# Graph attention heads on one core: leaky step moved to ScalarE and VectorE, weights to a DMA, next factor to ScalarE

## The chip, the cores and the metric

The kernel runs on one core of a Trainium2 chip. The metric is the time of one execution on the device in microseconds. Three executions of the kernel before took 2590.36, 2590.71 and 2590.79 us; the median is 2590.71.

## The reference

Four graph layers follow one another, each with a layer norm and a ReLU ahead and a residual behind. The change lies in the third, an attention over a graph of N = 1024 nodes for 8 batch elements. Eight heads with 128 hidden channels each are followed by an output attention with 64:

```
def gat_layer(x, graph, W, b):
    h = x @ W
    s = jnp.einsum('bnd,bmd->bnm', h, h) * graph
    s = jnp.where(s == 0.0, NEG_INF, s)
    a = jax.nn.softmax(s, axis=2)
    return jnp.einsum('bnm,bmd->bnd', a, h) + b
heads = jax.vmap(lambda W, b: gat_layer(flow_x, graph, W, b))(Wh, bh)
cat = jnp.moveaxis(heads, 0, 2).reshape(B, N, H * D)
x = jax.nn.leaky_relu(cat, negative_slope=0.01)
out = gat_layer(x, graph, W_out, b_out)
return jax.nn.leaky_relu(out, negative_slope=0.01)
```

The graph is a dense 1024x1024 matrix, mostly zeros, with row-normalised entries.

## The kernel before, in words

`heads(proj)` runs 64 passes, one for each pair of batch element and head, eight heads of one batch element in a row. A pass has eight steps j of 128 rows each. In a step TensorE makes the scores (L1109), VectorE multiplies them by the graph (`multiply`, L1139), finds their zeros (`find_zeros`, L1144: 1e16 where a score is zero) and masks (`mask`, L1149: adds that and takes the row's minimum). ScalarE takes the exponentials (L1162), TensorE transposes them (`turn`, L1119), ScalarE copies the transposes (`keep_turned`, L1172), and TensorE multiplies them with the values (`mix_values`, L1129), in two halves of 512 rows per pass.

The engines are in different passes and steps at one time; the order on each is written out by hand, with semaphores between. On VectorE the masks are one step behind the multiplications: in the step for j it does multiply j, mask j - 1, find_zeros j, for j from 4 to 11, where 8 to 11 are steps 0 to 3 of the next pass. `normalise` (L1490) divides a finished half by its row sums ahead of j = 4 and 8, `low_v` (L1482) stands behind j = 5, `invert` (L1157) behind j = 7 and 11.

What becomes of a finished half is worked on in the pass after it. TensorE multiplies it with the head's weights into one PSUM tile, `misc` (`head_out`, L1257), ScalarE adds the bias and makes the leaky step's two terms (`add_bias`, L1364 and L1366): 0.01 (x + b) into `cat`, and 0.99 max(x + b, 0) into `positive`. GpSimd adds the second to `cat` (`leaky`, L1424). When both halves are done, TensorE projects `cat` with the output weights (`project`, L1264), ScalarE copies the result (`keep_part`, L1372), and GpSimd adds it to the batch element's sum (L1454). The tile `misc` is used in a fixed order, counted by `misc_ok` and `misc_used`; `base` and `late` give a use its number.

GpSimd's order within a pass is: wait for `keep_part` of the pass before, copy this head's weights, its two bias columns and its output weights from `w_heads` to `w_now` (L1452), add the kept part (L1454), wait for the next factor's use and copy the factor of the head after next, `m_now` (L1457), then the two leaky steps. `m_now` is what `make_v` (L1249 to L1251) multiplies the keys with; ScalarE's `v_part` (L1357) reads the product.

In SyncE's queue `spread` sends a half's reciprocal sums to memory and back, laid out along the rows (L1272, L1275), twice a pass.

Of the eight passes of a batch element the fifth and sixth (heads 4 and 5, "turning") also transpose the next batch element's input (`turn_x`, `split_x`, `low_x`). There the two `head_out` come later (j = 8 on TensorE, around its `turn` 5) and the projection last. In the sixth, GpSimd stages the input after next (`stage_x`, L1428 and L1429) between its two leaky steps. The other six passes are called looped here, of which the last two stand behind the turning pair.

## Time and profile before

| | |
|---|---|
| median of 3 runs | 2590.71 us |
| the profiled execution | 2591.62 us |
| its span | 2589.8 us |
| PE busy | 2380.8 us, 92% |
| DVE busy | 2210.5 us, 85% |
| ACT busy | 1855.2 us, 72% |
| POOL busy | 691.4 us, 27% |
| granted TensorE clock over the span | 0.974 |

PE is TensorE, PEld its weight loads, DVE is VectorE, ACT ScalarE, POOL GpSimd, SP SyncE. The span runs from the first to the last instruction of the profiled execution; its own time is 1.8 us longer, and durations are compared within it. The heads fill the stretch from about 440 to 2174 us. Busy times include what an instruction waits inside itself, for a port, say; waits for semaphores are idle time. Matmuls are pipelined, and their ends are modelled.

### The profile page before, as it was taken

The page shows a single profiled execution, that of the slowest core. Times are in us where ns is not written, and L with a number is a line of the kernel's source. Part 1 is how long each engine was busy: PE and PEld are TensorE (multiplying, and loading weights), DVE is VectorE, ACT ScalarE, POOL GpSimd, SP SyncE. Part 2 cuts the span into 40 slices and gives each one's busy share as a digit, 9 for nine tenths or more (in the row PEclk, how much of TensorE's full clock was granted, in tenths as well). Part 3 has the DMA queues.
Part 4 walks back from the last instruction along what each step waited for, and adds up shares of the span by engine and source line. Part 5 has one row for each costly group of instructions (what it writes and reads, how often), then busy time and mean ns, then how long its engine had stood idle before and what let it go on. Part 6 is the DMA issues. An engine that isn't in the chain of part 4 may idle for free. (4 is left out here: it accounts for less than half of the span.)

```text
span 2589.8 us, 46889 instructions
## 1 busy us (share of the span) xinstructions
PE 2380.8 (92%) x14471; PEld 1511.9 (58%) x14471; DVE 2210.5 (85%) x3335; ACT 1855.2 (72%) x3479; POOL 691.4 (27%) x674
## 2 busy tenths in 40 slices
PE   4989976999999999999999999999999997999399
PEld 3779965555555555555555555555555553555277
DVE  5337747999999999999999999999999996999622
ACT  4436643887887888888888788778888875888453
POOL 1027832222122222222221222312222232454300
PEclk9989987999999999999999999999999998999799
DMA  4022100010110111110110110011101101000001
GB/s 117 0 41 50 42 9 25 17 21 21 20 22 19 22 21 21 22 21 17 22 22 21 22 22 21 17 22 21 21 22 22 21 18 45 1 0 0 0 1 33
DMA packets 93741, 58.38 MB, mean 23 GB/s; under 512 B 73448, under 2 KB 74992, under 8 KB 93424
## 3 DMA queue, kind: packets, MB, share of 16 engines
q1 hardware_dynamic: 93552, 56.06, 10.1%
q8 instruction: 94, 1.54, 0.3%
q14 instruction: 95, 0.78, 0.1%
HBM read 44.24 MB, written 4.46 MB: 19 GB/s over the span
## 5 line engine op out<-in xcount | busy, mean ns | idle before, releaser
L1119 PEld LDWEIGHTS turnedh<-ident,scoreh 128*128 128x128 f32 x4096 | 455.3, 141 | 322.7 <-issue 204.3
L1162 ACT ACTIVATE scoreh<-scoreh,lowh 128x1024 f32<-128x1024 f32 x514 | 595.7, 1159 | 64.3 <-DVE lowh L1149 64.3
L1149 DVE CUSTOM_DVE_ANT_0 scoreh<-scoreh,zeroh 128x1024 f32<-128x1024 f32 x515 | 635.5, 1234 | 0.0
L1139 DVE TENSOR_TENSOR scoreh<-s_psh,adjs 128x1024 f32<-128x1024 f32 x516 | 624.6, 1211 | 11.3 <-PE s_psh L1109 11.3
L1172 ACT ACTIVATE prob_th<-turnedh 128x512 f32<-128x512 f32 x1024 | 555.7, 599 | 66.5 <-PE turnedh L1119 66.2
L1119 PE MATMUL turnedh<-ident,scoreh 128*128 128x128 f32 x4096 | 548.6, 277 | 7.2 <-issue 3.8
L1129 PE MATMUL o_psh<-prob_th,valuesh 128*64 128x512 f32 x2064 | 499.6, 605 | 2.1 <-DVE o_norm L1490 2.1
L1424 POOL TENSOR_TENSOR cat<-cat,positive 128x512 f32<-128x512 f32 x130 | 186.1, 1431 | 835.4 <-ACT positive L1366 835.4
L1144 DVE TENSOR_SCALAR zeroh<-scoreh 128x1024 f32<-128x1024 f32 x516 | 400.1, 775 | 0.0
L1109 PE MATMUL s_psh<-v_hh,xx_hh 64*128 64x512 f32 x1032 | 234.8, 451 | 4.3 <-DVE scoreh L1139 1.8
L1129 PEld LDWEIGHTS o_psh<-prob_th,valuesh 128*64 128x64 f32 x2064 | 125.5, 136 | 193.4 <-issue 192.1
L1109 PE MATMUL s_psh<-v_hh,xx_lh 64*128 64x512 f32 x1032 | 204.3, 392 | 0.0
L1109 PE MATMUL s_psh<-v_lh,xx_hh 64*128 64x512 f32 x1032 | 204.0, 391 | 0.0
L1257 PE MATMUL misch<-o_norm,w_now 128*128 128x512 f32 x260 | 146.0, 643 | 35.0 <-DVE v_lh L1482 16.9
L1364 ACT ACTIVATE cat<-misch,w_now 128x512 f32<-128x512 f32 x130 | 89.4, 688 | 108.3 <-PE misch L1257 106.9
L1109 PEld LDWEIGHTS s_psh<-v_hh,xx_hh 64*128 64x128 f32 x1032 | 97.1, 184 | 68.9 <-issue 41.2
L1452 POOL COPY w_now<-w_heads 128x194 f32 (+1 forms) x64 | 50.8, 794 | 284.1 <-ACT part L1372 284.1
L811 ACT ACTIVATE w_rows<-prod,emb_t 128x128 f32<-128x128 f32 x256 | 73.2, 369 | 74.2 <-issue 53.9
L1457 POOL CAST m_now<-m_pair 128x256 fp32r (+1 forms) x64 | 68.1, 1065 | 194.1 <-PE misch L1251 194.1
L1109 PEld LDWEIGHTS s_psh<-v_lh,xx_hh 64*128 64x128 f32 x1032 | 97.4, 185 | 23.5
L397 PE MATMUL turned<-ident,rows 128*128 128x128 f32 x320 | 48.8, 308 | 65.8 <-ACT rows L436 65.8
L1162 ACT ACTIVATION_READ_ACCUMULATOR scoreh<-scoreh,lowh 128x1 f32 x514 | 105.8, 206 | 0.0
(227 smaller groups left out, 3929.5 us busy)
## 6 DMA issues: line engine op xcount, KB each, us to landing
rinv_rows<-rinv_line SPq DMA_DIRECT2D x128, 256.0 KB, 4.0
node_a<-y SPq DMA_DIRECT2D x21, 256.0 KB, 3.5
adjs<-in_adj SPq DMA_DIRECT2D x8, 512.0 KB, 7.0
res<-in_x SPq DMA_DIRECT2D x8, 256.0 KB, 5.0
res_kept<-res SPq DMA_DIRECT2D x8, 256.0 KB, 2.0
rinv_line<-rinvh SPq DMA_DIRECT2D x128, 2.0 KB, 1.4
res_again<-res_kept SPq DMA_DIRECT2D x1, 2048.0 KB, 8.0
out<-res_again SPq DMA_DIRECT2D x8, 256.0 KB, 2.6
```

Source lines behind the costliest of these rows:

```text
L811: ins = nc.scalar.activation(scaled[:, pair % 2, half, d - DV], late[half][:, :, d - DV], ACT.Copy, scale=emb_t[:, t % 2, dd:dd + 1])
L1109: ins = nc.tensor.matmul(self.s_ps[j % 2][:, half * HN:(half + 1) * HN], x[rows, xx, js], v[rows, slot], start=(n == 0), stop=(n == 2))
L1119: ins = nc.tensor.transpose(self.turned[k][:, m * P:(m + 1) * P], self.score[:, j % 4, c:c + P], ident[:])
L1129: ins = nc.tensor.matmul(self.o_ps[(m % 2) * C:(m % 2 + 1) * C, :], self.values[:, slot, m, :], self.prob_t[:, half, m, :], start=(m < 2), ...
L1139: nc.vector.tensor_tensor(self.score[:, j % 4, :], self.s_ps[j % 2][:], adjs[:, j, :], ALU.mult)\
L1144: nc.vector.tensor_scalar(self.zero[:, j % 2, :], self.score[:, j % 4, :], 0.0, -NEG_INF, ALU.is_equal, ALU.mult).then_inc(self.zero_ok, 1)
L1149: nc.vector.tensor_tensor_reduce(self.score[:, j % 4, :], self.score[:, j % 4, :], self.zero[:, j % 2, :], 1.0, 3.0e38, ALU.add, ALU.min, ...
L1162: nc.scalar.activation(self.score[:, j % 4, :], self.score[:, j % 4, :], ACT.Exp, scale=-1.0, bias=self.low[:, slot, j:j + 1], accum_out=s ...
L1172: nc.scalar.activation(self.prob_t[:, j // 4, 4 * k:4 * k + 4, (j % 4) * P:(j % 4 + 1) * P], self.turned[k][:].rearrange("p (m n) -> p m n ...
L1257: nc.tensor.matmul(misc[:], w_now[:, slot, 0:HID], o_norm[:, half], start=True, stop=True)\
L1364: nc.scalar.activation(cat[:, halves(half)], misc[:], ACT.Identity, bias=w_now[:, slot, HID:HID + 1], scale=SLOPE)
L1424: nc.gpsimd.tensor_tensor(cat[:, halves(half)], cat[:, halves(half)], positive[:], ALU.add)\
```

## The change

The leaky step is now max(0.01 y, y) with y = x + b. ScalarE's one copy per half writes y into `cat`, and VectorE makes the step in place with one scalar_tensor_tensor, behind j = 7 and j = 9, in the turning passes behind j = 9 and j = 10. The two bias columns become one, and the tile `positive` goes. `w_now` is filled by a DMA in SyncE's queue, ahead of the pass's two spreads, and the factor copy is made by ScalarE behind `v_part`. On GpSimd there remain the sum of the parts and the staging of the input.

```
-        w_heads = sb("w_heads", [P, H, HID + 2 + O])
+        w_heads = sb("w_heads", [P, H, HID + 1 + O])
...
-                    pe.wait_ge(w_ok, p + 1)
+                    pe.wait_ge(w_ok, 16 * p + 1)
...
-                    with sp.Fori(0, PASSES // 2) as i:
-                        for s in range(2):
-                            p = 2 * i + s
-                            for half in range(2):
-                                spread(sp, s, half, 2 * p + half + 1, 2 * p + half + 1, p + 1)
+                    sp.wait_ge(w_ok, 1)
+                    with sp.Fori(0, B) as b:
+                        for i, turning in pairs(sp):
+                            for s in range(2):
+                                p = H * b + 2 * i + s
+                                at = base(b, i, s, turning)
+                                wait_apart(sp, misc_used, at + 1)
+                                sp.dma_start(w_now[:, s], w_heads[:, (2 * i + s) % H, :]).then_inc(w_ok, 16)
+                                for half in range(2):
+                                    spread(sp, s, half, 2 * p + half + 1, 2 * p + half + 1, p + 1)
...
 def add_bias(a, slot, p, use, half):
-                    if half:
-                        a.wait_ge(cat_ok, 2 * p + 1)
                     a.wait_ge(misc_ok, use + 1)
-                    nc.scalar.activation(cat[:, halves(half)], misc[:], ACT.Identity, bias=w_now[:, slot, HID:HID + 1],
-                                         scale=SLOPE)
-                    nc.scalar.activation(positive[:], misc[:], ACT.Relu, bias=w_now[:, slot, HID + 1:HID + 2],
-                                         scale=1.0 - SLOPE).then_inc(misc_used, 1)
+                    nc.scalar.activation(cat[:, halves(half)], misc[:], ACT.Identity, bias=w_now[:, slot, HID:HID + 1])\
+                        .then_inc(misc_used, 1)
...
                                         v_part(a, at + V, 1 - s)
+                                        nc.scalar.activation(m_now[:], m_pair[:, (2 * i + s + 2) % H], ACT.Copy)\
+                                            .then_inc(m_ok, 1)
...
                                 wait_apart(pool, misc_used, at + 1)
-                                nc.gpsimd.tensor_copy(w_now[:, s], w_heads[:, (2 * i + s) % H, :]).then_inc(w_ok, 1)
-                                slot = (H * b + 2 * i + s + H - 2) // H
                                 nc.gpsimd.tensor_tensor(proj[:, slot, :], proj[:, slot, :], part[:], ALU.add)\
                                     .then_inc(proj_ok, 1)
-                                wait_apart(pool, misc_ok, at + V + 1)
-                                nc.gpsimd.tensor_copy(m_now[:], m_pair[:, (2 * i + s + 2) % H]).then_inc(m_ok, 1)
-                                leaky(pool, at + late(CAT[0], turning), 0)
                                 if turning and s:
                                     wait_apart(pool, misc_ok, at + V + 2)
                                     stage_x((b + 2) % B)
-                                leaky(pool, at + late(CAT[1], turning), 1)
...
+                def leaky(v, use, half):
+
+                    v.wait_ge(misc_used, use + 2)
+                    y = cat[:, halves(half)]
+                    nc.vector.scalar_tensor_tensor(out=y, in0=y, scalar=SLOPE, in1=y, op0=ALU.mult,
+                                                   op1=ALU.max).then_inc(cat_ok, 1)
...
+                                    if j in ((9, 10) if turning else (7, 9)):
+                                        half = int(j > 7 + 2 * turning)
+                                        leaky(v, base(b, i, s, turning) + late(CAT[half], turning), half)
                                     if j in (7, 11):
                                         att.invert(v, s, j // 8, T * p + 4 * (j // 8) + 4)
```

## Rows read from the trace of the kernel before

**Rows 1.** Busy time by engine, length, then PE, PEld, DVE, ACT, POOL, clock, DMA.
```profile
900.00:1200.00 300.00, 293.92 (x1779) 166.57 (x1780) 296.67 (x426) 245.87 (x449) 68.42 (x59) 1.00 0.11 21
```

**Rows 2.** Costliest groups of the page: count, busy us, mean ns, idle before, releaser.
```profile
L1149 DVE CUSTOM_DVE_ANT_0 scoreh<-scoreh,zeroh 128x1024 f32<-128x1024 f32 x515 | 635.5, 1234 | 0.0
L1139 DVE TENSOR_TENSOR scoreh<-s_psh,adjs 128x1024 f32<-128x1024 f32 x516 | 624.6, 1211 | 11.3 <-PE s_psh L1109 11.3
...
L1424 POOL TENSOR_TENSOR cat<-cat,positive 128x512 f32<-128x512 f32 x130 | 186.1, 1431 | 835.4 <-ACT positive L1366 835.4
L1144 DVE TENSOR_SCALAR zeroh<-scoreh 128x1024 f32<-128x1024 f32 x516 | 400.1, 775 | 0.0
```

**Rows 3.** Zero searches and masks by line: least, median and longest ns.
```profile
L1144 DVE TENSOR_SCALAR zeroh<-scoreh x516: 676/682/1928, 445.2 to 2158.6; 128x1024 f32<-128x1024 f32 x172
...
L1149 DVE CUSTOM_DVE_ANT_0 scoreh<-scoreh,zeroh x515: 1202/1208/1756, 448.2 to 2157.5; 128x1024 f32<-128x1024 f32 x172
```

**Rows 4.** VectorE in a looped pass, in order of time: start, duration, [idle before].
```profile
921.01 0.65 DVE L1490 TENSOR_TENSOR o_norm<-o_psh,rinv_rows 128x512 f32<-128x512 f32 x1
...
926.74 0.68 DVE L1144 TENSOR_SCALAR zeroh<-scoreh 128x1024 f32<-128x1024 f32 x1
927.63 1.23 DVE L1139 TENSOR_TENSOR scoreh<-s_psh,adjs 128x1024 f32<-128x1024 f32 x1 [0.21 <-PE s_psh L1109]
...
929.91 0.69 DVE L1144 TENSOR_SCALAR zeroh<-scoreh 128x1024 f32<-128x1024 f32 x1
...
931.65 1.48 DVE L1149 CUSTOM_DVE_ANT_0 scoreh<-scoreh,zeroh 128x1024 f32<-128x1024 f32 x1
```

**Rows 5.** The other engines in the same pass, in order of time.
```profile
921.79 1.12 PE L1257 MATMUL misch<-o_norm,w_now 128*128 128x512 f32 x2
...
928.21 1.08 PE L1264 MATMUL misch<-cat,w_now 128*64 128x512 f32 x4
...
929.34 0.60 ACT L1372 ACTIVATE part<-misch 128x512 f32<-128x512 f32 x1 [0.84 <-PE misch L1264]
...
930.15 0.65 POOL L1452 COPY w_now<-w_heads 128x194 f32 x1 [4.47 <-ACT part L1372]
...
930.76 1.27 POOL L1454 TENSOR_TENSOR proj<-proj,part 128x512 f32 x1
```

**Rows 6.** A leaky step of GpSimd in a turning pass, and VectorE beside it.
```profile
1001.90 1.47 POOL L1424 TENSOR_TENSOR cat<-cat,positive 128x512 f32<-128x512 f32 x1 [13.60 <-ACT positive L1366]
...
1002.13 1.78 DVE L1144 TENSOR_SCALAR zeroh<-scoreh 128x1024 f32<-128x1024 f32 x1
```

**Rows 7.** Three close starts of GpSimd and VectorE, the last two in the output attention.
```profile
2155.72 0.69 DVE L1144 TENSOR_SCALAR zeroh<-scoreh 128x1024 f32<-128x1024 f32 x1
...
2155.82 1.72 POOL L1465 TENSOR_TENSOR proj<-proj,part 128x512 f32<-128x512 f32 x1 [4.33 <-ACT part L1372]
...
2261.60 0.74 POOL L1582 TENSOR_TENSOR proj<-slope,above 128x256 f32 x1 [0.32 <-POOL above L1579]
2261.65 1.77 DVE L1149 CUSTOM_DVE_ANT_0 scoreo<-scoreo,zeroo 128x1024 f32<-128x1024 f32 x1
...
2310.80 2.28 POOL L1578 TENSOR_SCALAR slope<-y 128x256 f32<-128x256 f32 x1 [0.16 <-POOL y L1575]
2310.82 1.21 DVE L1149 CUSTOM_DVE_ANT_0 scoreo<-scoreo,zeroo 128x1024 f32<-128x1024 f32 x1
```

**Rows 8.** VectorE's operations of this kind, 128x512, by line: least, median, longest ns.
```profile
L668 DVE SCALAR_TENSOR_TENSOR act<-act,stat x16: 691/692/1424, 215.2 to 429.2; 128x512 f32<-128x512 f32 x16
...
L1482 DVE SCALAR_TENSOR_TENSOR v_lh<-misch,v_hh x65: 672/677/691, 441.5 to 2140.4; 128x512 fp32r<-128x512 f32 x65
```

**Rows 9.** ScalarE: a 128x512 copy by line; the copy behind the exponentials in time.
```profile
L1409 ACT ACTIVATE valuesh<-act 128x512 f32 x64 | 41.0, 640 | 0.0
...
913.36 1.09 ACT L1172 ACTIVATE prob_th<-turnedh 128x512 f32<-128x512 f32 x2 [0.63 <-PE turnedh L1119]
```

**Rows 10.** SyncE's last issue of a pass.
```profile
935.39 0.32 SPq L1275 DMA_DIRECT2D rinv_rows<-rinv_line  x1
```

More of the change, by code:

```diff
@@ L236, in _ @@
                         sp.dma_start(w_heads[k * C:(k + 1) * C, :, 0:HID], wh.rearrange("h c d -> c h d")).then_inc(loaded, 16)
-                    sp.dma_start(w_heads[:, :, HID + 2:], w_out.rearrange("(h d) o -> d h o", d=P)).then_inc(loaded, 16)
+                    sp.dma_start(w_heads[:, :, HID + 1:], w_out.rearrange("(h d) o -> d h o", d=P)).then_inc(loaded, 16)
                     sp.dma_start(b_proj[:], b_out.partition_broadcast(P)).then_inc(loaded, 16)
@@ L278, in _ @@
                     a.wait_ge(pe_done, 2)
-                    nc.scalar.activation(w_heads[:, :, HID], pb[:, 0:H], ACT.Copy, scale=SLOPE)
-                    nc.scalar.activation(w_heads[:, :, HID + 1], pb[:, 0:H], ACT.Copy, scale=1.0 - SLOPE)\
-                        .then_inc(act_done, 1)
+                    nc.scalar.activation(w_heads[:, :, HID], pb[:, 0:H], ACT.Copy).then_inc(act_done, 1)
                     a.wait_ge(pe_done, 3)
@@ L1191, in heads @@
                 m_now = sb("m_now", [P, 2, P], F32R, ctx=ctx)
-                w_now = sb("w_now", [P, 2, HID + 2 + O], ctx=ctx)
+                w_now = sb("w_now", [P, 2, HID + 1 + O], ctx=ctx)
                 cat = sb("cat", [P, N], ctx=ctx)
@@ L1196, in heads @@
                 rinv_line = nc.dram_tensor("rinv_line", (2, HN), F32, kind="Internal").ap()
-                positive = sb("positive", [P, HN], ctx=ctx)
                 part = sb("part", [P, HN], ctx=ctx)
@@ L1279, in _ @@
                     sp.wait_ge(att.start_ok, 5)
-                    with sp.Fori(0, PASSES // 2) as i:
-                        for s in range(2):
-                            p = 2 * i + s
-                            for half in range(2):
-                                spread(sp, s, half, 2 * p + half + 1, 2 * p + half + 1, p + 1)
+                    sp.wait_ge(w_ok, 1)
[8 more added lines that the diff above has]
+                                    spread(sp, s, half, 2 * p + half + 1, 2 * p + half + 1, p + 1)
                     for half in range(2):
                         sp.wait_ge(rows_ok[half], 16 * PASSES + 1)
+                    sp.wait_ge(w_ok, 16 * PASSES + 1)
                 @block.tensor
@@ L1319, in head_pair @@
                                 elif not turning and q == 3:
-                                    project(pe, p, at + PROJ, w_now[:, 1 - s, HID + 2:])
+                                    project(pe, p, at + PROJ, w_now[:, 1 - s, HID + 1:])
                                 elif not turning:
@@ L1333, in head_pair @@
                                 elif turning and q == 3:
-                                    project(pe, p, at + late(PROJ, turning), w_now[:, 1 - s, HID + 2:])
+                                    project(pe, p, at + late(PROJ, turning), w_now[:, 1 - s, HID + 1:])
                     with pe.Fori(0, B // 2) as pair:
@@ L1346, in _ @@
                         head_out(pe, 1, p, at + half, half)
-                    project(pe, p, at + 2, w_now[:, 1, HID + 2:])
+                    project(pe, p, at + 2, w_now[:, 1, HID + 1:])
                 def split_x(a, slot, k):
@@ L1418, in _ @@
                     keep_part(a, p, at + 2)
-                def leaky(pool, use, half):
-                    wait_apart(pool, misc_used, use + 2)
-                    nc.gpsimd.tensor_tensor(cat[:, halves(half)], cat[:, halves(half)], positive[:], ALU.add)\
-                        .then_inc(cat_ok, 1)
                 def stage_x(b):
@@ L1465, in _ @@
                     nc.gpsimd.tensor_tensor(proj[:, B, :], proj[:, B, :], part[:], ALU.add).then_inc(proj_ok, 1)
-                    for half in range(2):
-                        leaky(pool, at + half, half)
                     pool.wait_ge(misc_used, at + 4)
@@ L1529, in _ @@
                         normalise(v, p, half)
+                        leaky(v, 3 + PER_BATCH * B + half, half)
         def output_attention(proj):
```

1 line of the change is left out of this document (added).

## Prediction, made before the result was known

> **What bounds the kernel now.** The page's busy shares come first, then the stretches, then one looped pass in order of time. In 300 us in the middle of the heads VectorE is busy 296.67 us, TensorE 293.92, ScalarE 245.87, GpSimd 68.42, at full TensorE clock [rows 1]. The two first are both nearly full, so the next view asks which of them waits for the other. VectorE's 516 multiplications (L1139) had 11.3 us of idle time ahead of them, all of it for TensorE's scores; its masks (L1149) and zero searches (L1144) none [rows 2]. In a looped pass that wait is 0.21 us, once, ahead of the multiplication at 927.63 [rows 4]. TensorE in turn starts the second product with a head's weights at 921.79, 0.13 us after VectorE's o_norm ended (921.01 + 0.65) [rows 4, 5]. So the pass is a loop through VectorE in which TensorE has about as little to spare. What is added to VectorE shows in the time, less the few tenths for which it waits.
>
> But VectorE's busy time is not all work. A zero search takes 682 ns in the median and 775 in the mean, a mask 1208 and 1234 [rows 2, 3]. The long ones stand beside GpSimd: an L1424 that runs from 1001.90 to 1003.37 makes the zero search that starts at 1002.13 last 1.78 us [rows 6], and the mask at 931.65 lasts 1.48 while GpSimd's L1454 is at work [rows 4, 5]. I call this a stall. All stalls of the heads together: 516 x (775 - 682) = 48.0 us in L1144 and 515 x (1234 - 1208) = 13.4 us in L1149, 61.4 us.
>
> **The change, part by part.**
>
> *The leaky step.* ScalarE loses one of two copies per half (it is not the bound: no gain counted). GpSimd loses 130 additions L1424. VectorE gains 130 operations of 128x512 in place, both inputs in SBUF. The trace has no such operation alone; the nearest are two of the same kind and size: L668, all in SBUF, 692 ns, and L1482, one input in PSUM, 677 ns [rows 8]. Consecutive VectorE instructions overlap by some 0.07 us (the multiplication at 927.63 with 1.23 and a mask with 1.21 take 2.28 us up to the start of the zero search at 929.91 [rows 4]), so one costs its engine 0.61 us; bounds 0.35 (half a zero search's 682 ns, if it ran at that operation's rate) and 0.69. 130 x 0.61 = 79.3 us added to VectorE.
>
> *What VectorE gets back.* First the wait for scores: in a looped pass the second leaky step stands just where VectorE waited (behind the zero search of 926.74, ahead of the multiplication of 927.63), so 11.3 us of idle time are filled. Then the stalls. GpSimd's L1424, L1452 and L1457 go, and with them what they caused. L1454 stays, but at another moment. If no stall were left, the sum is 79.3 - 61.4 - 11.3 = +6.6 us.
>
> *Where L1454 now falls.* This decides most of the size. L1454 now follows keep_part (L1372) without the copy of w_now ahead of it. In the clock of the looped pass [rows 4, 5]: TensorE's chain from the o_norm of 921.01 to the projection at 928.21 has nothing new ahead of it, since the second leaky step ends at 926.74 + 0.61 + 0.69 = 928.04, and 0.13 more makes 928.17. So keep_part still runs from 929.34 to 929.94. GpSimd's first instruction came 0.21 after that; L1454 needs a little more address arithmetic, I take 0.25: it comes at 930.19. VectorE's multiplication moves from 927.63 to 926.74 + 0.61 + 0.61 = 927.96 and the zero search behind it from 929.91 to 930.24. GpSimd is thus 0.05 us ahead of a zero search, within a mask. Who wins then can be read from three close starts [rows 7]. GpSimd 0.05 ahead of a mask (2261.60 against 2261.65): the mask took 1.77. GpSimd 0.02 ahead (2310.80): the mask took 1.21 and GpSimd waited. GpSimd 0.10 behind a zero search (2155.82 against 2155.72): the zero search took 0.69, GpSimd 1.72 in place of 1.27, and VectorE lost nothing. Here it is a coin toss, which can fall differently in passes whose address arithmetic differs. The price of a lost toss is that of [rows 6]: 1.78 - 0.68 = 1.10 us, against 0.27 for the mask of 931.65 before.
>
> In the two of eight passes per batch element whose projection is issued in the turning pair, the second leaky step comes one multiplication later, and TensorE's projection must wait for it. From its start: 0.69 to its end, 0.13 to the projection, 1.13 to keep_part, 0.60 for that, 0.25: 2.80 us; VectorE reaches the zero search after 0.61 + 2.28 = 2.89. GpSimd is 0.09 ahead: stall. So 2 stalls per batch element are likely and 6 are tosses. I take 4 of 8: 4 x 8 batch elements x 1.10 = 35.2 us; bounds 0 and 70.4.
>
> The Trainium skill (SBUF — State Buffer, "Who interferes with whom") says that VectorE and GpSimd share a port pair that the first to issue holds for its whole instruction. In [rows 6] that instruction ended 1.24 us after the zero search's start, and the stall is 1.10; by the rule 32 stalls would cost 4.5 us more, and the time would be 2641.
>
> *The staging of the next input* (two GpSimd copies per batch element) now follows its own wait and not a leaky step, and can meet a mask: between none and two stalls of 1.10 per batch element, 0 to 17.6 us; I take 0.5 per element, nearer to none since most of such a copy can run beside a multiplication: 4 us.
>
> *The factor copy on ScalarE.* 64 copies of 128x256, between 0.3 and 0.64 us (half of, and all of, the 640 ns of a 128x512 copy, L1409), each ahead of the exponentials; the copy behind them waited 0.63 us for TensorE (913.36) [rows 9]. I take 0.37 us, hidden there; without that cover it is 64 x 0.37 = 24 us on ScalarE, which is idle 54 of 300 us.
>
> *The weights by DMA.* SyncE issues 64 more transfers, each behind keep_part of the pass before. In SyncE's order it stands behind the second spread of that pass, whose last issue is at 935.39, some 5.5 us after that wait is over [rows 10, 5], and ahead of the first spread of the next pass, whose reciprocal stands just ahead of the o_norm one pass after 921.01, at some 946.7. The weights are used a pass later, 25 us on. Nothing waits: 0. Were a transfer late, TensorE's product with it would wait, in every pass.
>
> *Waits.* On VectorE the leaky step waits for ScalarE's copy, with the next multiplication behind it. If the copy follows its product (921.79) as keep_part follows the projection, 1.13 us behind its start and 0.6 to 0.7 long, it ends at 923.6, against 927.35 where the leaky step starts: 3.7 us of slack.
>
> **The sum.** +6.6 + 4 + 35.2 = +45.8 us on the profiled execution's 2591.62 (span 2589.8 and 1.8 around it): 2637.4. The median of the runs, 2590.71, is 0.91 below that execution: **2636 us**, 1.8% slower. A run tells a change from none at about 0.2%, 5 us.
>
> **Rivals.**
> 1. *All tosses lost.* 8 stalls per batch element: 6.6 + 4 + 70.4, 2672; with two tosses won, 2654. For it: GpSimd comes within the mask by my numbers. Against: 0.05 us is the edge, and a longer address arithmetic puts it behind.
> 2. *Few or no stalls,* at most two per batch element: 2597 (6.6 alone) to 2619 (6.6 + 4 + 17.6). For it: L1465 at 2155.82, the one time L1454's twin stood without the copy ahead of it, came behind the zero search and cost VectorE nothing. Against: there no leaky step stood ahead and the registers were constant.
> 3. *Faster: a cheap leaky step.* If the in-place operation, both of whose inputs are one tile, ran at the zero search's rate, it would cost 0.35 us: 130 x 0.35 = 45.5 us against 72.7 given back, -27 us, 2564 without stalls, 2588 with two per batch element. It decides from 72.7 / 130 = 0.56 us downwards. Against it L668 at 692 ns, whose rate is that of the mask.
> 4. *No change: TensorE is the bound* and hides VectorE's growth, 2586 to 2596. For it 293.92 of 300 us busy; against it VectorE's 3 us of idle time in the same stretch.
>
> **Chances.** Forecast 0.42: three to five stalls per batch element, 2624 (6.6 + 26.4, no staging stall) to 2649 (6.6 + 8 + 44); rival 1 0.23; rival 2 0.21; rival 3 0.07; rival 4 0.07. The range reaches from rival 2's lower end into rival 1: 2598 to 2664, which leaves out rival 3, rival 4 and the case of eight stalls, some 0.2. The forecast's own range is 2624 to 2649. Slower by over 0.2%: 0.42 + 0.23 + 0.18 (rival 2 without its lowest end) = 0.83; within 0.2%: 0.03 of rival 2 and 0.06 of rival 4, 0.09; faster: 0.08.
>
> **What would show it.** VectorE's new group: 130 operations near 0.68 us, with no idle time for ScalarE ahead of them. L1139's idle time for scores near zero. L1144's mean: 682 without stalls, 682 + 32 x 1100 / 516 = 750 with four per batch element; its longest still about 1.78. In a looped pass, L1454 either starts just ahead of a zero search of 1.78 us or just behind one of 0.69 and then lasts 1.7. The time from one multiplication of the same place to the next pass's: 25.69 now, 26.2 without a stall, 27.3 with one. I would be wrong if VectorE showed idle time for scores or for weights, if the leaky step took much less than 0.6, or if L1454 met the multiplications instead.

## The result, and the profile after

The changed kernel takes **2622.71 us** (median of 4 runs, 2621.16 to 2625.21); the kernel before, beside it, 2590.75 (2590.36 to 2592.78). The ratio is 1.0118, with a 95% interval of 1.0105 to 1.0132: 32 us slower, 1.2%. The forecast was 2636 in a range of 2598 to 2664; the time lies within the range, and 1.3 us below the forecast's own part of it, which began at 2624. The profiled execution took 2622.91, with a span of 2621.1 us against 2589.8 before.

The same stretch as in [rows 1], 300 us in the middle of the heads (length, then PE, PEld, DVE, ACT, POOL, clock, DMA share, GB/s):

```profile
900.00:1200.00 300.00, 287.33 (x1738) 162.68 (x1737) 298.13 (x441) 234.06 (x428) 21.04 (x13) 1.00 0.11 24
```

GpSimd has gone from 68.42 us busy to 21.04, ScalarE from 245.87 to 234.06, TensorE from 293.92 to 287.33, at the same clock. VectorE, which had 3.3 us free, now has 1.9. The work came off the engines with time to spare and went to the one without.

VectorE's groups on the page after, which answer to [rows 2] (L1137 was L1139, L1147 was L1149, L1142 was L1144), and the one instruction that GpSimd has left in a pass, the sum of parts (L1454 before):

```profile
L1137 DVE TENSOR_TENSOR scoreh<-s_psh,adjs 128x1024 f32<-128x1024 f32 x516 | 627.1, 1215 | 1.9 <-PE s_psh L1107 1.7
L1147 DVE CUSTOM_DVE_ANT_0 scoreh<-scoreh,zeroh 128x1024 f32<-128x1024 f32 x515 | 625.5, 1215 | 0.0
...
L1142 DVE TENSOR_SCALAR zeroh<-scoreh 128x1024 f32<-128x1024 f32 x516 | 381.7, 740 | 0.0
L1449 POOL TENSOR_TENSOR proj<-proj,part 128x512 f32 x64 | 102.8, 1607 | 1531.8 <-ACT part L1371 1531.8
```

The new group, from VectorE's groups by line:

```profile
L1479 DVE SCALAR_TENSOR_TENSOR cat<-cat 128x512 f32<-128x512 f32 x130 | 88.9, 684 | 9.3 <-ACT cat L1365 9.3
```

Its 9.3 us of idle time are those of the last two operations, behind the loop (7.31 and 1.96 us); in the loop VectorE never waits for ScalarE's copy. The idle time for scores fell from 11.3 us to 1.9, and the masks from 1234 ns to 1215. But zero searches, forecast at 750 in the mean, are still at 740: the sum holds up 23 of the 516.

Two of the stalls and two passes without one, VectorE's zero search beside GpSimd's sum in order of time (start, duration, and idle time before):

```profile
1019.88 1.92 POOL L1449 TENSOR_TENSOR proj<-proj,part 128x512 f32 x1 [28.33 <-ACT part L1371]
1019.94 0.69 DVE L1142 TENSOR_SCALAR zeroh<-scoreh 128x1024 f32<-128x1024 f32 x1
...
1047.61 1.30 POOL L1449 TENSOR_TENSOR proj<-proj,part 128x512 f32 x1 [16.05 <-ACT part L1371]
1047.68 1.78 DVE L1142 TENSOR_SCALAR zeroh<-scoreh 128x1024 f32<-128x1024 f32 x1
...
1072.04 1.28 POOL L1449 TENSOR_TENSOR proj<-proj,part 128x512 f32 x1 [23.13 <-ACT part L1371]
1072.06 1.81 DVE L1142 TENSOR_SCALAR zeroh<-scoreh 128x1024 f32<-128x1024 f32 x1
...
1099.34 0.69 DVE L1142 TENSOR_SCALAR zeroh<-scoreh 128x1024 f32<-128x1024 f32 x1
1099.50 1.67 POOL L1449 TENSOR_TENSOR proj<-proj,part 128x512 f32 x1 [26.18 <-ACT part L1371]
```

At 1047.61 and 1072.04 the sum has the ports, the shared pair of which the prediction speaks: it takes 1.28 to 1.30, and the zero search 1.1 us more than 0.69. At 1099.50 the zero search has them and the sum waits inside itself: 1.67. The sum's group mean of 1607 ns, against the 1.27 us of [rows 5], is this waiting, which costs nothing. I call each such meeting a toss, and give the eight sums of a batch element their place, 0 to 7, in the order of the loop; those of places 5 and 6 follow the projections issued in the turning pair. Place 5, at 1019.88, is the odd one: recorded 0.06 us ahead, and yet the loser. In places 5 and 6 the sum meets the zero search of step 11, in the other six that of step 10.

In a looped pass, the second leaky step and the start of the multiplication behind it, from pass to pass:

```profile
934.51 0.69 DVE L1479 SCALAR_TENSOR_TENSOR cat<-cat 128x512 f32<-128x512 f32 x1
935.12 1.22 DVE L1137 TENSOR_TENSOR scoreh<-s_psh,adjs 128x1024 f32<-128x1024 f32 x1
...
961.27 1.22 DVE L1137 TENSOR_TENSOR scoreh<-s_psh,adjs 128x1024 f32<-128x1024 f32 x1
...
1069.78 1.21 DVE L1137 TENSOR_TENSOR scoreh<-s_psh,adjs 128x1024 f32<-128x1024 f32 x1
...
1097.06 1.22 DVE L1137 TENSOR_TENSOR scoreh<-s_psh,adjs 128x1024 f32<-128x1024 f32 x1
```

From 935.12 to 961.27 it is 26.15, a pass without a stall; from 1069.78 to 1097.06, with the stall of 1072.06 in it, 27.28. All the experiments can be read by this distance. The table has it for every kernel, in us, worked out from the starts of the same 64 multiplications in each trace, as the median over the eight batch elements. A column is named by the place of the sum that falls in it; 0 is the way over the loop's end.

| kernel | 1 | 2 | 3 | 4 | 5 | 6 | 7 | 0 | median run |
|---|---|---|---|---|---|---|---|---|---|
| before | 25.70 | 25.69 | 25.69 | 28.81 | 29.00 | 25.36 | 25.70 | 27.15 | 2590.7 |
| after | 27.27 | 26.16 | 26.16 | 26.75 | 27.73 | 27.87 | 27.28 | 27.94 | 2622.7 |
| e1 sum behind the zero search | 26.16 | 26.16 | 26.16 | 26.75 | 27.73 | 26.76 | 26.16 | 27.87 | 2599.3 |
| e2 sum in the mask | 27.25 | 27.25 | 27.25 | 27.84 | 27.73 | 26.76 | 27.26 | 27.91 | 2643.7 |
| e7 sum a little later | 26.16 | 26.16 | 26.16 | 26.75 | 27.73 | 26.76 | 26.16 | 27.89 | 2598.8 |
| e3 leaky step alone | 26.49 | 26.49 | 26.49 | 27.08 | 27.72 | 27.09 | 26.49 | 28.17 | 2617.8 |
| e6 leaky step of one column | 25.59 | 25.60 | 25.59 | 26.71 | 27.19 | 25.45 | 25.59 | 27.11 | 2556.7 |
| e4 moves alone | 25.60 | 25.59 | 25.58 | 28.45 | 29.77 | 26.33 | 25.59 | 27.05 | 2600.0 |
| e5 moves, GpSimd held back | 25.58 | 25.58 | 25.58 | 26.69 | 29.43 | 25.45 | 25.59 | 26.99 | 2571.7 |
| e8 and the staging too | 25.59 | 25.58 | 25.58 | 26.69 | 27.42 | 25.60 | 25.59 | 27.01 | 2561.0 |
| e9 held back, no moves | 25.70 | 25.70 | 25.70 | 27.06 | 28.33 | 25.79 | 25.69 | 27.10 | 2578.5 |
| e10 leaky step shared out | 25.59 | 25.58 | 25.58 | 26.85 | 28.78 | 26.91 | 25.58 | 27.03 | 2582.7 |
| e11 e10, two tiles | 25.59 | 25.58 | 25.58 | 26.84 | 27.96 | 25.84 | 25.60 | 27.21 | 2567.2 |
| e12 e8, two tiles | 25.59 | 25.58 | 25.58 | 26.68 | 27.43 | 25.59 | 25.60 | 27.18 | 2558.3 |

Before and after differ by 4.05 us per batch element in these medians, 32.4 for eight, which is the measured difference. Of the 32 us, the experiments have to tell how much is the leaky step and how much the sum's new moment.

### The profile page after: what moved, and what is told of

It reads as the page before. It is cut to its first block and busy times, and to the rows that moved or that the text cites. A ratio compares the mean times of both kernels' runs of the same rounds, so it can differ in the third digit from the quotient of the medians.

```text
span 2621.1 us, 46756 instructions
## 1 busy us (share of the span) xinstructions
PE 2383.6 (91%) x14471; PEld 1514.0 (58%) x14471; DVE 2250.4 (86%) x3465; ACT 1816.5 (69%) x3412; POOL 413.6 (16%) x416
## 5 line engine op out<-in xcount | busy, mean ns | idle before, releaser
L1137 DVE TENSOR_TENSOR scoreh<-s_psh,adjs 128x1024 f32<-128x1024 f32 x516 | 627.1, 1215 | 1.9 <-PE s_psh L1107 1.7
L1147 DVE CUSTOM_DVE_ANT_0 scoreh<-scoreh,zeroh 128x1024 f32<-128x1024 f32 x515 | 625.5, 1215 | 0.0
L1142 DVE TENSOR_SCALAR zeroh<-scoreh 128x1024 f32<-128x1024 f32 x516 | 381.7, 740 | 0.0
L1449 POOL TENSOR_TENSOR proj<-proj,part 128x512 f32 x64 | 102.8, 1607 | 1531.8 <-ACT part L1371 1531.8
L1254 PEld LDWEIGHTS misch<-o_norm,w_now 128*128 128x128 f32 x260 | 38.7, 188 | 132.2 <-issue 64.5
L1107 PEld LDWEIGHTS s_psh<-v_hh,xx_lh 64*128 64x128 f32 x1032 | 98.1, 187 | 11.5
L469 DVE TENSOR_TENSOR cols_l<-turned,cols_h 128x512 fp32r<-128x512 f32 x80 | 52.0, 687 | 59.8 <-ACT cols_h L442 59.6
```

The lines of the kernel that those rows point to most:

```text
L1107: ins = nc.tensor.matmul(self.s_ps[j % 2][:, half * HN:(half + 1) * HN], x[rows, xx, js], v[rows, slot], start=(n == 0), stop=(n == 2))
L1137: nc.vector.tensor_tensor(self.score[:, j % 4, :], self.s_ps[j % 2][:], adjs[:, j, :], ALU.mult)\
L1142: nc.vector.tensor_scalar(self.zero[:, j % 2, :], self.score[:, j % 4, :], 0.0, -NEG_INF, ALU.is_equal, ALU.mult).then_inc(self.zero_ok, 1)
L1147: nc.vector.tensor_tensor_reduce(self.score[:, j % 4, :], self.score[:, j % 4, :], self.zero[:, j % 2, :], 1.0, 3.0e38, ALU.add, ALU.min, ...
L1254: nc.tensor.matmul(misc[:], w_now[:, slot, 0:HID], o_norm[:, half], start=True, stop=True)\
L1449: nc.gpsimd.tensor_tensor(proj[:, slot, :], proj[:, slot, :], part[:], ALU.add)\
```

## The experiments

### Is it the stalls of the sum? (e1, e2, e7)

e1 holds the sum back until the zero search of step 11 is over; e2 only until the multiplication of step 11 is, so that it falls into the mask ahead of that zero search; e7 only delays it by two waits that are already fulfilled. All three are the changed kernel with a line ahead of the sum:

```diff
                                 wait_apart(pool, misc_used, at + 1)
+                                wait_apart(pool, att.zero_ok, T * p + 4)    # e1
+                                wait_apart(pool, att.s_used, T * p + 6)     # e2
+                                wait_apart(pool, misc_used, at + 1)         # e7, twice
                                 nc.gpsimd.tensor_tensor(proj[:, slot, :], proj[:, slot, :], part[:], ALU.add)
```

> The changed kernel, with GpSimd's sum (L1449) held back until VectorE's zero search of step 11 is over, so that it runs beside the division and a multiplication, which did not meet it in the trace. Theory (VectorE's added 79 us less the stalls given back, plus 23 new stalls of zero searches by the sum): the 23 stalls of 1.1 us go, 25 us, 2597 us, 6 above before; the zero searches' mean 682 ns; pass to pass 26.16, in the pass behind the turning pair 26.8 in place of 27.87. Rival (the added time is in the moved weights and factor, the stalls only fill time that would be spent waiting): 2620 to 2623, the stalls gone and as much idle time in their place.

Measured: 2599.31 us (2597.24 to 2600.71), ratio to before 1.0028 (1.0016 to 1.0039). The stalls in the loop are gone, and the zero search's group shows it:

```profile
L1142 DVE TENSOR_SCALAR zeroh<-scoreh 128x1024 f32<-128x1024 f32 x516 | 355.8, 690 | 0.0
```

The stalls cost 2622.7 - 2599.3 = 23.4 us by the medians, 2621.1 - 2595.4 = 25.7 by the two spans; 23 stalls of 1.11 make 25.5, of which one lies behind the loop and stays in e1. What is left of the change, 8.6 us, is the price of the leaky step on VectorE less what it gave back; the forecast had 6.6.

> The changed kernel, with GpSimd's sum released at the end of VectorE's multiplication of step 11, so that it comes within the mask that follows. Theory: the sum then stalls the zero search behind that mask in all passes, except perhaps the one kind in eight where it comes later and lost the toss: 56 to 64 stalls in place of 23, 36 to 45 us more, 2659 to 2668. Rival (stalls fill waiting time): 2623 to 2630.

Measured: 2643.74 us (2642.87 to 2644.35), ratio 1.0198 (1.0183 to 1.0214), 44.4 more than e1:

```profile
L1142 DVE TENSOR_SCALAR zeroh<-scoreh 128x1024 f32<-128x1024 f32 x516 | 407.4, 789 | 0.0
```

49 stalls, not 64, and 15 us less than the theory's 2659. The table says which are missing: in places 5 and 6 the sum's part comes so late that the mask is nearly over and its wait is already fulfilled; the wait then only delays the sum, to 0.06 to 0.08 us behind the zero search, and the passes are e1's 27.73 and 26.76. Nor does the stall in place 0 cost anything: 27.91 against 27.87, since VectorE waits at the loop's end anyway (its idle time ahead of o_norm falls from 12.1 us to 4.2). One more stands behind the loop, in e1 as well. The 40 others at 1.09 make 43.6 of the 44.4. So the theory's price was right and its count was not; the rival, by which stalls only fill time that would be spent waiting, falls.

> The changed kernel with two further waits, both already fulfilled, ahead of GpSimd's sum: it comes some 0.05 to 0.1 us later, and nothing else changes. Theory (a stall is decided by which of the two engines is ready first, by a few hundredths): the passes in which the sum is recorded 0.01 to 0.03 us ahead of the zero search no longer stall, those at 0.066 perhaps not either; 13 to 23 stalls fewer, 2598 to 2609. Rival (the order of the two does not decide, GpSimd gets in whenever it is there during the mask): the same 23 stalls, 2618 to 2626.

Measured: 2598.79 us (2597.47 to 2600.38), ratio 1.0027 (1.0017 to 1.0038), the same as e1. No wait for VectorE was added here, only about 0.12 us, and all 22 stalls of the loop are gone. Places 6 and 7 again, with the sum now behind:

```profile
1042.31 0.68 DVE L1142 TENSOR_SCALAR zeroh<-scoreh 128x1024 f32<-128x1024 f32 x1
1042.37 1.79 POOL L1451 TENSOR_TENSOR proj<-proj,part 128x512 f32 x1 [16.17 <-ACT part L1371]
...
1065.60 0.68 DVE L1142 TENSOR_SCALAR zeroh<-scoreh 128x1024 f32<-128x1024 f32 x1
1065.68 1.73 POOL L1451 TENSOR_TENSOR proj<-proj,part 128x512 f32 x1 [21.53 <-ACT part L1371]
```

So 24 us of the 32 hang on a tenth of a microsecond ahead of GpSimd's sum. Who is ready first decides; how far the recorded starts tell that is shown by the table of the tosses below.

### The two halves of the change (e3, e4)

e3 has the leaky step on VectorE, with the weights and the next factor copied by GpSimd as before; e4 has the two moves, with the leaky step as before. Against the changed kernel, e3 is:

```diff
...
-                                wait_apart(sp, misc_used, at + 1)
-                                sp.dma_start(w_now[:, s], w_heads[:, (2 * i + s) % H, :]).then_inc(w_ok, 16)
...
-                                        nc.scalar.activation(m_now[:], m_pair[:, (2 * i + s + 2) % H], ACT.Copy)\
-                                            .then_inc(m_ok, 1)
...
+                                nc.gpsimd.tensor_copy(w_now[:, s], w_heads[:, (2 * i + s) % H, :]).then_inc(w_ok, 1)
...
+                                wait_apart(pool, misc_ok, at + V + 1)
+                                nc.gpsimd.tensor_copy(m_now[:], m_pair[:, (2 * i + s + 2) % H]).then_inc(m_ok, 1)
```

and e4 is the same lines the other way round, in the kernel before.

> One part of the change alone: the leaky step on VectorE; the weights and the factor are still copied by GpSimd. Theory (the leaky step makes the time): 79.3 us added, 34.8 us of stalls by GpSimd's leaky step and some 10 us of idle time given back, +34, 2625 within 8 us, since the copy of the weights now comes where the sum came and the factor's stalls (10 us) stay. Rival (the moves cost): as far below the changed kernel as the moves cost, 2600 or less.

Measured: 2617.80 us (2613.57 to 2618.80), ratio 1.0100 (1.0084 to 1.0115). The leaky step alone makes the kernel 27 us slower. GpSimd's two copies and the sum stall VectorE by 0.15 to 0.19 us at a time, 107 times, 18.1 us in all:

```profile
L1142 DVE TENSOR_SCALAR zeroh<-scoreh 128x1024 f32<-128x1024 f32 x516 | 371.6, 720 | 0.0
```

That is about the 18.5 us between e3 and e1. The moves then take these small stalls away and bring 23 large ones, 23.4 us: after is 4.9 us above e3.

> The other part alone: weights by DMA and factor by ScalarE, the leaky step on ScalarE and GpSimd as before. Theory: nothing waits for the moves; the stalls by the copies (12 us) go and those of the masks by the sum (13 us) too, since the sum comes behind the zero search; but looped passes are held at about 25.6 by TensorE, so that only about 1 us per batch element is gained, 2578 to 2587. Rival (the moves cost): 2595 or more.

Measured: 2599.98 us (2597.74 to 2601.89), ratio 1.0030 (1.0018 to 1.0041): the moves alone are slower, too, where the theory had them 4 to 13 us faster. The time is one that the rival named (2595 or more), but not for its reason: no instruction waits for a moved copy. The looped passes did what the theory said, 25.58. But without the copy of the weights ahead of it the sum comes earlier, and in places 5 and 6 it now holds up a zero search for 1.09 us where copy and sum together cost it 0.14 in the kernel before:

```profile
1013.33 1.98 POOL L1461 TENSOR_TENSOR proj<-proj,part 128x512 f32 x1 [4.86 <-ACT part L1378]
...
1014.09 1.76 DVE L1144 TENSOR_SCALAR zeroh<-scoreh 128x1024 f32<-128x1024 f32 x1
```

VectorE's groups in e4, with that mean of 789:

```profile
L1149 DVE CUSTOM_DVE_ANT_0 scoreh<-scoreh,zeroh 128x1024 f32<-128x1024 f32 x515 | 630.7, 1225 | 0.0
L1139 DVE TENSOR_TENSOR scoreh<-s_psh,adjs 128x1024 f32<-128x1024 f32 x516 | 626.8, 1215 | 14.8 <-PE s_psh L1109 14.3 <-PE turnedh L1119 0.4
L1144 DVE TENSOR_SCALAR zeroh<-scoreh 128x1024 f32<-128x1024 f32 x516 | 407.2, 789 | 0.0
```

16 such stalls make 17.4 us; without them, by this sum, e4 would stand at 2582.6, within the range. The theory counted what the moves take away and not where they put what stays, which is what the prediction itself had warned of for the whole change.

### What does the leaky step cost VectorE? (e6)

e1 with the leaky step on one column of each half, the other 511 left out:

```diff
-                    y = cat[:, halves(half)]
+                    y = cat[:, half * HN:half * HN + 1]
```

> The changed kernel with the sum held behind the zero search (e1), and VectorE's leaky step done on one column of each half only, the other 511 left out: the instruction, its wait and its place stay, its length goes. Theory (the leaky step costs VectorE 0.6 us each, but below 25.58 us per looped pass TensorE holds the pass, as in e4): the six looped passes of a batch element go from 26.16 to about 25.6, the turning ones by as much, 2599 - 64 x 0.6 = 2561, so 2550 to 2568. If VectorE alone set the time: 2599 - 130 x 0.62 = 2519. Rival (the leaky step is hidden beside TensorE): 2595 to 2600.

Measured: 2556.70 us (2555.05 to 2558.17), ratio 0.9866 (0.9851 to 0.9881), 42.6 us below e1. VectorE's groups:

```profile
L1137 DVE TENSOR_TENSOR scoreh<-s_psh,adjs 128x1024 f32<-128x1024 f32 x516 | 627.0, 1215 | 17.7 <-PE s_psh L1107 16.3
...
L1480 DVE SCALAR_TENSOR_TENSOR cat<-cat 128x1 f32<-128x1 f32 x130 | 19.4, 149 | 9.3 <-ACT cat L1365 9.3
```

130 x (684 - 149) ns = 69.6 us were taken from VectorE, and the time fell by 42.6: the passes run into a floor. The looped ones stop at 25.59, as in e4, e5 and e8, and VectorE's wait for TensorE's scores rises from e1's 1.7 us to 16.3. Who waits for whom turns round between the two, as the waits within 900 to 1200 us show (us in total, times, longest), TensorE's in e1 and VectorE's in e6:

```profile
PE misch L1254 <- DVE o_norm L1487: 4.7, 9, 0.6
...
DVE scoreh L1137 <- PE s_psh L1107: 2.7, 9, 0.3
```

In e1's looped passes VectorE waits for nothing, in e6's (905 to 980 us) TensorE. So TensorE holds the looped pass at 25.58, before's 25.69 was 0.11 above that, and the leaky step makes VectorE the bound by 0.57 per looped pass.

### GpSimd keeps the leaky step, and is held back (e5, e8, e9)

If the stalls alone are GpSimd's price, the leaky step can stay there. e5 is e4, whose sum waits as in e1, and whose leaky steps in the turning pair wait for the zero searches of steps 8 and 9; in e8 the staging of the next input waits, too. e9 is the kernel before with the two waits of the leaky steps. In all three the staging also changes its place: it stood between the two leaky steps, and stands ahead of both.

```diff
-                                leaky(pool, at + late(CAT[0], turning), 0)
                                 if turning and s:
                                     wait_apart(pool, misc_ok, at + V + 2)
+                                    wait_apart(pool, att.zero_ok, T * p + 7)    # e8
                                     stage_x((b + 2) % B)
+                                if turning:
+                                    wait_apart(pool, att.zero_ok, T * p + 9)
+                                leaky(pool, at + late(CAT[0], turning), 0)
+                                if turning:
+                                    wait_apart(pool, att.zero_ok, T * p + 10)
                                 leaky(pool, at + late(CAT[1], turning), 1)
```

> The moves alone (e4), and GpSimd's instructions held back until the zero search that they would meet is over: the sum behind that of step 11, the staging behind the sum, and in the turning passes the two leaky steps behind those of steps 8 and 9. Theory (what GpSimd still costs in e4 is the stalls and nothing else): 16 stalls of the sum (17.4 us) and the 32 long stalls of the leaky steps (some 34 us) go, 2600 - 17 - 34 = 2549; looped passes stay at TensorE's 25.58, and the turning passes may find the same floor, so 2548 to 2565, faster than either kernel. Rival (VectorE only exchanges the stalls for waits on TensorE or on the later leaky steps): 2580 to 2600.

Measured: 2571.65 us (2566.86 to 2573.14), ratio 0.9916 (0.9902 to 0.9929): faster than either kernel, though 7 us above the range. All 48 stalls went; two things came in their place. The same groups of VectorE:

```profile
L1149 DVE CUSTOM_DVE_ANT_0 scoreh<-scoreh,zeroh 128x1024 f32<-128x1024 f32 x515 | 642.6, 1248 | 0.0
L1139 DVE TENSOR_TENSOR scoreh<-s_psh,adjs 128x1024 f32<-128x1024 f32 x516 | 626.6, 1214 | 22.6 <-PE s_psh L1109 22.5
...
L1144 DVE TENSOR_SCALAR zeroh<-scoreh 128x1024 f32<-128x1024 f32 x516 | 357.8, 693 | 0.0
```

407.2 - 357.8 = 49.4 us came off the zero searches; 642.6 - 630.7 = 11.9 went to the masks and 22.6 - 14.8 = 7.8 to waiting for scores. The net 29.7 is near the measured 28.3. And the staging, in its new place, now meets both a mask and a zero search. The leaky step and the staging beside VectorE:

```profile
996.35 1.27 POOL L1432 TENSOR_TENSOR cat<-cat,positive 128x512 f32<-128x512 f32 x1 [16.27 <-DVE zeroh L1144]
...
997.14 1.56 DVE L1149 CUSTOM_DVE_ANT_0 scoreh<-scoreh,zeroh 128x1024 f32<-128x1024 f32 x1
...
1013.52 1.62 DVE L1149 CUSTOM_DVE_ANT_0 scoreh<-scoreh,zeroh 128x1024 f32<-128x1024 f32 x1
1014.01 1.61 POOL L1437 COPY batch_x<-act 128x512 f32 x1
...
1015.08 1.08 DVE L1144 TENSOR_SCALAR zeroh<-scoreh 128x1024 f32<-128x1024 f32 x1
```

Started behind a zero search, GpSimd's 1.27 us run beside the multiplication and reach only 0.48 into the mask, which is 0.35 longer. A lost zero search costs three times that.

> The moves with GpSimd held back (e5), and the staging of the next input held back as well, until the zero search of step 6 is over. In e5 it cost each batch element 0.4 us in a mask and 0.4 in a zero search. Theory (these are on the path): 8 x 0.8 = 6.5 us less than e5's 2571.65, 2563 to 2568. Rival (the turning passes have waits on TensorE there that take the place): 2569 to 2574.

Measured: 2561.03 us (2560.51 to 2561.62), ratio 0.9879 (0.9864 to 0.9894), 10.6 less than e5 and 2 below the theory's range. It is more than the 6.5 of the stalls, since waiting for scores went with them:

```profile
L1139 DVE TENSOR_TENSOR scoreh<-s_psh,adjs 128x1024 f32<-128x1024 f32 x516 | 626.8, 1215 | 14.1 <-PE s_psh L1109 13.7 <-PE turnedh L1119 0.2
L1144 DVE TENSOR_SCALAR zeroh<-scoreh 128x1024 f32<-128x1024 f32 x516 | 354.7, 687 | 0.0
```

The wait for scores fell from 22.6 us to 14.1, and the table has the gain in the pass of place 5, 29.43 to 27.42. In both kernels TensorE waits in that pass for the two operations of `low_x`, 1.86 us in e5 and 1.30 in e8. In two of e5's eight batch elements that pass took 28.0 already; in the six others the multiplication that ends it waited another 1.4 us for scores. Why it can come out both ways there is open.

> The kernel before, with nothing of the change, and only GpSimd's leaky steps of the turning passes held back until the zero searches of steps 8 and 9 are over. It tells what e5's gain comes from. Theory (it is the stalls of the leaky steps, not the moved copies): the 32 stalls of 1.09 go, some of it comes back as stalled masks and waits as in e5, looped passes stay at 25.69 (0.11 above e5's, 5 us in all): 2570 to 2580. Rival (the moves are what makes e5 fast): 2584 to 2592.

Measured: 2578.52 us (2574.59 to 2579.94), ratio 0.9942 (0.9929 to 0.9956). Two waits in the kernel before and the staging put ahead of them, with nothing of the change, make it 0.6% faster. No run has the two waits without the staging's new place. On VectorE that place is a cost: in the trace before, the staging lengthened no instruction of VectorE on its own; in e9 it holds up a mask and a zero search by 0.41 us each in every batch element. The price is seen in the masks, 1262 ns against 1234 before, and the gain in the zero searches, 716 against 775:

```profile
L1149 DVE CUSTOM_DVE_ANT_0 scoreh<-scoreh,zeroh 128x1024 f32<-128x1024 f32 x515 | 649.7, 1262 | 0.0
...
L1144 DVE TENSOR_SCALAR zeroh<-scoreh 128x1024 f32<-128x1024 f32 x516 | 369.3, 716 | 0.0
```

So of e8's gain of 1.2% about half comes with e9's edit, the timing of GpSimd's leaky steps; the other half comes with the moves, the sum and the staging held back. By themselves the moves lose.

### Sharing the leaky step out (e10, e11, e12)

In the turning pair TensorE was thought to wait for the leaky step, which VectorE does in 0.68 us and GpSimd in 1.3. The traces show this wait where VectorE makes the step (6.9 us over the loop in after), but in e8's loop they show none. e10 is e8, with VectorE doing the addition in these two passes alone:

```diff
+                                if not turning:
+                                    for half in range(2):
+                                        leaky(pool, at + CAT[half], half)
...
+                                    if turning and j in (9, 10):
+                                        half = j - 9
+                                        v.wait_ge(misc_used, base(b, i, s, turning) + late(CAT[half], turning) + 2)
+                                        nc.vector.tensor_tensor(cat[:, halves(half)], cat[:, halves(half)], positive[:], ALU.add)\
+                                            .then_inc(cat_ok, 1)
```

> As e8, but in the two turning passes of a batch element VectorE does the leaky step's addition (behind the zero searches of steps 9 and 10), and GpSimd in the six others. Theory: looped passes stay at TensorE's 25.58, where GpSimd's addition costs nothing; in the turning passes, in which TensorE waits for the leaky step, VectorE's 0.6 us costs less than GpSimd's 1.3 that begins only behind a zero search: 26.7 and 27.7 as in e1 where e5 has 26.7 and 29.4, 8 x 1.5 = 12 us less than e8, 2552 to 2562. Rival (VectorE's four operations per batch element are on the path and the wait is not): 8 x 2 x 0.6 more than e8, 2572 to 2580.

Measured: 2582.69 us (2580.58 to 2586.91), ratio 0.9967 (0.9955 to 0.9979): 22 us slower than e8, and above both ranges. VectorE's, ScalarE's and TensorE's rows of a turning pass say why:

```profile
998.73 0.68 DVE L1536 TENSOR_TENSOR cat<-cat,positive 128x512 f32<-128x512 f32 x1
...
999.52 0.69 ACT L1370 ACTIVATE cat<-misch,w_now 128x512 f32<-128x512 f32 x1 [2.54 <-DVE cat L1536]
...
1001.32 1.14 PE L1119 MATMUL turnedh<-ident,scoreh 128*128 128x128 f32 x8 [1.50 <-ACT prob_th L1172]
```

`positive` is one tile for both halves, so ScalarE's second pair of copies waits until VectorE has added the first. VectorE adds only where that stands in its order, and ScalarE's next copies for TensorE stand behind the waiting one. An in-order engine was made to wait for a step late in another's order, and it passed the wait on to a third. e11 gives each half its own tile and drops that wait; e12 does the same to e8:

```diff
-                positive = sb("positive", [P, HN], ctx=ctx)
+                positive = sb("positive", [P, 2, HN], ctx=ctx)
...
-                    if half:
-                        a.wait_ge(cat_ok, 2 * p + 1)
...
```

> As e10, but ScalarE's second copies (positive) have a tile for each half, so that its second pair of copies no longer waits for VectorE's addition of the first half. Theory (in e10 that wait held ScalarE for 2.5 to 2.8 us per turning pass, and TensorE with it): the stops of 1.5 and 1.8 us that TensorE shows there go, 8 x 3 = 24 us at most; the turning passes come to those of e1 (26.75, 27.73, 26.76 in place of 26.85, 28.78, 26.91): 8 x 1.3 = 10 us less than e10's 2582.7, 2566 to 2576, behind e8. Rival (VectorE's own four operations made e10 slow): 2579 to 2585.

Measured: 2567.15 us (2566.16 to 2569.61), ratio 0.9905 (0.9889 to 0.9922), 15.5 below e10: the wait was the cause of that much, and VectorE's four operations were not what made e10 slow. Still it stands 6 us behind e8, and 9 behind e12, which has the same two tiles. TensorE now has the wait that e8 did not have (in the loop, us in total, times, longest):

```profile
PE misch L1264 <- DVE cat L1534: 7.0, 16, 0.6
```

So the sharing itself costs.

> As e8, with the same tile for each half and without that wait; all leaky steps on GpSimd. Theory (in e8 ScalarE's wait for GpSimd's first leaky step is off the path, since looped passes stand at TensorE's 25.58 and the second leaky step is held back in the turning ones anyway): 2557 to 2563. Rival (the wait costs in the turning passes): 2545 to 2556.

Measured: 2558.25 us (2557.10 to 2560.79), ratio 0.9866 (0.9850 to 0.9883). This is the fastest version that leaves nothing out, 1.3% below the kernel before; from e8 it can't be told (2.8 us in 2560, and the passes of the table are the same but for the way over the loop's end, 27.18 against 27.01).

## Why the prediction was right, and where it was not

**What bounds the kernel: right, with a limit that it did not put in numbers.** The loop goes through VectorE, and TensorE has little to spare: e6 shows how little, 25.69 against a floor of 25.58 per looped pass. Above that floor what is added to VectorE shows in the time: a looped pass takes 26.16 in e1, 0.47 more than before. Below it does not: of the 69.6 us that e6 took off, 42.6 showed.

**The leaky step: right.** 684 ns in the mean against 0.68 forecast; 0.60 from the start of one to the next instruction (934.51 to 935.12 in the trace of after is 0.61), and so 130 x 0.60 = 78 us against 79.3. Rival 3, the cheap one, needed less than 0.56.

**What VectorE gets back: nearly right.** The wait for scores gave 9.4 of the 11.3 us. GpSimd's old stalls went as forecast: in e1 the zero searches are at 690 and the masks at 1213, against medians of 682 and 1208 [rows 3], so 54.7 of the 61.4 us came back; the rest is mostly that all of them ran some 5 ns longer in that execution (medians 686 and 1214). The base, leaky step against all that, came to 8.6 us by the medians (5.6 by the spans) where 6.6 was forecast.

**The place of the sum: right. The number of stalls: too high.** The step that failed is "I take 4 of 8", and in it the two stalls called likely. The trace after has 23 stalls where 32 were taken, at 1.11 us where 1.10 was taken. This term is worth 23.4 us by e1, not 35.2. The single tosses went like this, worked out from the starts of the 64 sums and the zero searches beside them:

| place | sum ahead of the zero search, us | stalls |
|---|---|---|
| 0, 2 and 4 (without the loop's first sum) | -0.18 to -0.01 | none |
| 3 | -0.014 to 0.022 | 1 of 8, the one at 0.022 |
| 1 | -0.023 to 0.027 | 5 of 8, those at 0.023 and more |
| 7 | 0.014 to 0.031 | 8 of 8 |
| 6 | 0.063 to 0.069 | 8 of 8 |
| 5 | 0.055 to 0.078 | none |

The prediction named places 5 and 6 as likely stalls, 0.09 ahead by its clock. Both came at 0.06 to 0.08, and place 5 lost every time: 8 of 16, which is 8.8 us of the 11.8 too much. With these two counted in full, "4 of 8" leaves 2 of the 6 tosses, 16 of 48, and they gave 14. That this came so near is luck: by the prediction's clock all six were 0.05 ahead, give or take their address arithmetic; in the trace they stand between 0.18 behind and 0.03 ahead, and two places gave 13 of the 14. 23 stalls are 2.9 per batch element, at the edge between the forecast and rival 2; the time is 4 us above rival 2's upper end, and e7 shows that 0.12 us would have made rival 2 true. Rival 1 falls, as do rivals 3 and 4: TensorE's floor is real (e6), but lies below what VectorE needs. (Rival 3's 2588 is mis-added: its 2564 with two stalls per batch element and the staging's 4 us comes to 2585.)

**The staging: too high.** Taken at 4 us, it cost nothing: GpSimd waited inside its own copy. That it can cost is shown by e5, where in another place it took 0.8 us of VectorE's time per batch element, 6.5 in all, within the bounds of 0 and 17.6.

**The moves: right for the whole.** No instruction waited for the weights' DMA or the factor in any trace, and e4's looped passes are at TensorE's floor with both in place. The factor copy took ScalarE 0.41 us, where 0.37 was taken. What the moves did cost is in the term before: they set the sum's new moment.

**Together:** 8.6 + 0 + 23.4 = 32.0, where 6.6 + 4 + 35.2 = 45.8 was forecast. Of the 13.8 too much, 11.8 are the count of the stalls, 4.0 the staging, and -2.0 the base.

**Still open.** Why place 5 loses the toss with the lead with which place 6 wins it: the mask, the zero search and the sum have the same forms, and their starts lie within 0.02 us of each other in the two. And why the pass of place 5 comes out in two lengths in e5 and e9. That it takes 27.4 even in e8, where VectorE has neither its leaky step nor a long stall, is no riddle: VectorE is busy there for 27.3 us, with 1.4 us for the two operations of `low_x` and 0.7 us by which masks beside GpSimd last longer on top of the 25.3 of a looped pass.

## What to carry to other kernels

When work is taken off a shared, secondary engine, look up where its remaining instructions land in the bound engine's order: here that was worth 24 of 32 us, and e7 moved it with 0.1 us. Before handing such work to the bound engine, try holding it back until the instruction that it blocks is over; two waits behind the right zero searches and the staging put ahead of them, with no work moved to another engine, made e9 0.6% faster where the whole change is 1.2% slower. And follow every wait that a move creates to what stands behind it on the in-order engine that waits (e10).

## What the runs showed of the hardware that was not expected

A stall is shorter than what is left of the instruction that has the ports. At 1047.68 the sum had 1.23 us to go, and the zero search took 1.10 more than 0.68; in the other direction the sum of 1099.50 was left behind by a zero search that ended at 1100.03, and ran 1.14 us past it, against 1.28 to 1.30 for a sum that has the ports. In e5 the leaky step reached 0.48 into the mask, which grew by 0.35. Each time the loss is some 0.13 to 0.16 us less than the overlap; whether that much of the blocked instruction was already done or ran beside the other is not shown.

The Trainium skill (SBUF — State Buffer, "Who interferes with whom") says that the engine that issues first holds the shared pair for its whole instruction, and that the other blocks fully. The traces agree that the loser waits for the winner's end, less these 0.13 to 0.16 us. That the first to issue wins they bear out to within 0.02 us of recorded start in seven places of eight; in place 5 the sum is recorded 0.055 to 0.078 ahead and loses all eight times, so there the recorded start does not tell who was first.

A blocked instruction is recorded as a longer one, not as a later one. GpSimd's sum shows 1607 ns in the mean where it took 1388 before, and that is mostly waiting which cost nothing; a busy time that grew on an engine can be the good side of a toss.
